# A two-layer graph network on one core: layer 2's features projected by node, its logits from GpSimd products and VectorE sums

### Which function is being tuned?

```python
h = maximum(layernorm(x), 0);  x = x + layer1(h, adj)      # 6 heads, q k v projections, mask, softmax, output projection
h = maximum(layernorm(x), 0);  x = x + layer2(h, adj)

def layer2(feat_in, ...):
    h = einsum('bnd,ade->bane', feat_in, W)                # 12 heads of 32
    th = tanh(h)
    attn_src = einsum('bane,aeo->bano', th, w_src)         # one number for each node and head
    attn_dst = einsum('bane,aeo->bano', th, w_dst)
    attn = attn_src + swapaxes(attn_dst, 2, 3)
    attn = where(attn >= 0, attn, 0.2 * attn)
    attn = softmax(where(~adj[:, None], -999.0, attn), axis=-1)
    out = elu(concat_heads(einsum('banm,bame->bane', attn, h) + b))
    gate = sigmoid(feat_in @ H_w.T + H_b)
    return gate * out + (1 - gate) * feat_in
```

### Which lines change?

Layer 2's features are projected by node: four products of 9 matmuls over 384 columns instead of three over 512. ScalarE only takes their tanh. VectorE adds the bias while it copies the features out of PSUM. The logits no longer come from TensorE: for three tiles GpSimd multiplies the tanh by both weight vectors (128x768), for the fourth VectorE does, and VectorE sums each head's 32 products. The largest and smallest destination logits are found in two steps, with two small transposes between them; four small transposes turn the source logits to rows, and one small matmul spreads the largest ones over the partitions. The destination exponentials are taken by node, so they and the features are no longer turned. The statistics of the next but one graph's layer norm move up into the second norm, GpSimd's `h + 1` moves behind the 12 steps, the fourth gate product moves ahead of the four spreading matmuls, and the weight vectors are loaded already repeated over the 128 partitions.

```diff
-        wsd_f = sb("wsd_f", [P, FC, ROWS])
+        bias_1 = sb("bias_1", [P, DH1])
+        wsd_f = sb("wsd_f", [P, 2, D])
+        ones_c = sb("ones_c", [P, 1])
...
+            def dot_product(b, t):
+                pool.wait_ge(th_ready, b * TT + t + 1)
+                settle(pool)
+                nc.gpsimd.tensor_tensor(prod[t], th[:, t].unsqueeze(1).to_broadcast([P, 2, D]), wsd_f[:],
+                                        ALU.mult).then_inc(prod_ready, 1)
...
+                for t in range(TT - 1):
+                    dot_product(b, t)
                 if more2:
                     root(b + 2, 0)
-                filled(pool, b, "norm2", TT - 1)
-                pool.wait_ge(resid_ready, (b + 1) * TT)
-                settle(pool)
-                for t in range(TT):
-                    nc.gpsimd.tensor_scalar(hn[:, t], hn[:, t], 1.0, 1.0, ALU.add, ALU.mult).then_inc(h2p_ready, 1)
...
                     norm1(b + 2)
                 for n in range(STEPS):
                         make_gate(b, n % TT)
                 if more:
                     add_bias(b + 1)
+                filled(pool, b, "norm2", TT - 1)
+                pool.wait_ge(resid_ready, (b + 1) * TT)
+                settle(pool)
+                for t in range(TT):
+                    nc.gpsimd.tensor_scalar(hn[:, t], hn[:, t], 1.0, 1.0, ALU.add, ALU.mult).then_inc(h2p_ready, 1)
+                if more:
                     for t in range(TT):
...
-                    filled(act, b, "feat", c)
-                    ps = bank_of(b, "feat", c)
-                    nc.scalar.activation(th[:, c], ps[:], ACT.Tanh).then_inc(th_ready, 1)
-                    mark_drained(nc.scalar.activation(feat[:, c], ps[:], ACT.Identity,
-                                                      bias=bias_c[:, 3 * NPAIR:3 * NPAIR + 1]), b, "feat", c)
-                act.wait_ge(logits_b_full, b + 1)
-                nc.scalar.activation(rows_b, acc[1][64:64 + ROWS], ACT.Copy).then_inc(logits_b_ready, 1)
-                act.wait_ge(gated, START + b * TT)
-                for t in range(TT):
-                    filled(act, b, "tok", t)
-                    mark_drained(nc.scalar.activation(h_tok[:, t], bank_of(b, "tok", t)[:, 0:D], ACT.Copy),
-                                 b, "tok", t)
-                act.wait_ge(dstat_step, b * 5 + 5)
-                nc.scalar.activation(uq_rows[0:NH1], dd_rows[DROW:ROWS], ACT.Exp)
-                nc.scalar.activation(uq_rows[DROW:ROWS], dd_rows[DROW:ROWS], ACT.Exp,
-                                     scale=LEAKY - 1.0).then_inc(rows_ready, 1)
+                for t in range(TT):
+                    filled(act, b, "feat", t)
+                    dst = th[:, t] if t < TT - 1 else acc[0][:, 0:D]
+                    nc.scalar.activation(dst, bank_of(b, "feat", t)[:, 0:D], ACT.Tanh).then_inc(th_ready, 1)
                 act.wait_ge(logits_used, b + 1)
-                nc.scalar.activation(r_full, x_rows, ACT.Exp, scale=1.0 - LEAKY)
-                nc.scalar.activation(r_rows[0:NH1], x_rows, ACT.Exp, scale=1.0 - LEAKY).then_inc(rows_ready, 1)
+                nc.scalar.activation(r_rows[0:NH1], x_rows, ACT.Exp, scale=1.0 - LEAKY)
+                nc.scalar.activation(r_full, x_rows, ACT.Exp, scale=1.0 - LEAKY).then_inc(rows_ready, 1)
+                drained(act, b, "top", 0)
+                nc.scalar.activation(uqT[:, :, 0:NH1], dd, ACT.Exp)
+                nc.scalar.activation(uqT[:, :, NH1:NDOT], dd, ACT.Exp, scale=LEAKY - 1.0).then_inc(uq_ready, 1)
                 tanh_gate(b, 0)
-                drained(act, b, "uq", 0)
...
+            def token_sum(b, t):
+                if t == 0:
+                    dve.wait_ge(gated, START + b * TT)
+                dve.wait_ge(th_ready, b * TT + t + 1)
+                settle(dve)
+                mark_drained(nc.vector.tensor_tensor(
+                    h_tok[:, t].rearrange("p (a e) -> p a e", a=NH1),
+                    bank_of(b, "feat", t)[:, 0:D].rearrange("p (a e) -> p a e", a=NH1),
+                    bias_1[:].unsqueeze(1).to_broadcast([P, NH1, DH1]), ALU.add), b, "feat", t)
+            def last_product(b):
+                nc.vector.tensor_tensor(prod[TT - 1], acc[0][:, 0:D].unsqueeze(1).to_broadcast([P, 2, D]),
+                                        wsd_f[:], ALU.mult).then_inc(last_prod_ready, 1)
+            def dot_sum(b, t):
+                if t < TT - 1:
+                    dve.wait_ge(prod_ready, b * (TT - 1) + t + 1)
+                else:
+                    dve.wait_ge(last_prod_ready, b + 1)
+                settle(dve)
+                nc.vector.tensor_reduce(dots[:, t], prod[t].rearrange("p k (a e) -> p (k a) e", a=NH1),
+                                        AX_X, ALU.add).then_inc(dots_ready, 1)
...
+                if more2:
+                    dve.wait_ge(x_loaded, 16 * (b + 2) + 16)
+                    tile_stats(b + 2, 0, 0)
                 shifts(b, 1, TT - 1)
+                if more2:
+                    for t in range(1, TT):
+                        tile_stats(b + 2, 0, t)
                 turned_low(b, 1, 0)
                 turned_low(b, 1, 1)
                 turned_low(b, 1, 2)
                 turned_low(b, 1, 3)
                 if more:
                     qk_low(b + 1, 0, "q")
+                if more2:
+                    for step in (mean, variance):
+                        for t in range(TT):
+                            step(b + 2, 0, t)
+                if more:
                     qk_low(b + 1, 1, "q")
...
+                token_sum(b, 0)
+                token_sum(b, 1)
+                dot_sum(b, 0)
+                token_sum(b, 2)
+                dot_sum(b, 1)
+                token_sum(b, 3)
+                last_product(b)
+                dot_sum(b, 2)
+                dot_sum(b, 3)
+                dve.wait_ge(dots_ready, (b + 1) * TT)
+                dst = dots[:, :, NH1:NDOT].rearrange("p t h -> p h t")
+                nc.vector.tensor_reduce(tops[:, 0], dst, AX_X, ALU.max)
+                nc.vector.tensor_reduce(tops[:, 1], dst, AX_X, ALU.min).then_inc(tops_ready, 1)
+                gate_sum(b, 0)
+                ps = bank_of(b, "top", 0)
+                dve.wait_ge(tops_turned, b + 1)
+                settle(dve)
+                nc.vector.tensor_reduce(dstat[:, 0:1], ps[0:NH1, 0:P], AX_X, ALU.max).then_inc(dstat_step, 1)
+                nc.vector.tensor_reduce(dstat[:, 1:2], ps[0:NH1, P:2 * P], AX_X, ALU.min).then_inc(dstat_step, 1)
+                dve.wait_ge(dstat_step, 3 * b + 2)
+                nc.vector.tensor_scalar(diag, ident_f[0:NH1, 0:NH1], dstat[:, 0:1], None,
+                                        ALU.mult).then_inc(diag_ready, 1)
+                nc.vector.tensor_tensor(dstat[:, 2:3], dstat[:, 0:1], dstat[:, 1:2],
+                                        ALU.subtract).then_inc(dstat_step, 1)
+                dve.wait_ge(dstat_step, 3 * b + 3)
+                dve.wait_ge(src_turned, b + 1)
+                nc.vector.tensor_scalar(x_rows, acc[1][0:NH1], dstat[:, 0:1], dstat[:, 2:3],
+                                        ALU.add, ALU.min).then_inc(logits_used, 1)
+                gate_sum(b, 1)
+                filled(dve, b, "top", 0)
+                mark_drained(nc.vector.tensor_tensor(
+                    dd, dots[:, :, NH1:NDOT], ps[:, 2 * P:2 * P + NH1].unsqueeze(1).to_broadcast([P, TT, NH1]),
+                    ALU.subtract), b, "top", 0)
                 if more2:
-                    norm1(b + 2)
...
-                dve.wait_ge(rows_ready, 2 * b + 2)
+                    for t in range(TT):
+                        shifts(b + 2, 0, t)
+                dve.wait_ge(rows_ready, b + 1)
                 nc.vector.tensor_tensor(r_rows[DROW:ROWS], r_full, r_rows[0:NH1].bitcast(F32),
                                         ALU.subtract).then_inc(rlo_ready, 1)
+                dve.wait_ge(uq_ready, b + 1)
+                settle(dve)
+                nc.vector.tensor_scalar(nqT[:], uqT[:, :, NH1:NDOT], -1.0, None, ALU.mult).then_inc(nq_ready, 1)
+                for g in range(NG):
+                    ins = nc.vector.tensor_copy(u_den[:, :, g, :, g], uqT[:, :, g * HG:(g + 1) * HG])
                 gate_sum(b, 2)
-                drained(dve, b, "uq", 0)
...
...
+            def turn_dots(b):
+                bank_free(pe, b, "top", 0)
+                pe.wait_ge(tops_ready, b + 1)
+                settle(pe)
+                for k in range(2):
+                    ins = nc.tensor.transpose(bank_of(b, "top", 0)[0:NH1, k * P:(k + 1) * P], tops[:, k], ident_f[:])
+                ins.then_inc(tops_turned, 1)
+                for t in range(TT):
+                    ins = nc.tensor.transpose(acc[1][0:NH1, t * P:(t + 1) * P], dots[:, t, 0:NH1], ident_f[:])
+                ins.then_inc(src_turned, 1)
+            def spread_top(b):
+                pe.wait_ge(diag_ready, b + 1)
+                settle(pe)
```

(141 more changed lines are left out.)

### What does the profiler show before the change?

One profiled execution on the slowest core, in us unless ns is written; L12 is line 12 of the kernel. 1 busy time (PEld: TensorE's weight loads), 2 busy tenths in 40 slices (PEclk: granted clock), 3 DMA queues, 4 the chain that ended last, 5 costly groups with the idle time before them and its releaser, 6 DMA issues.

```text
span 1713.0 us, 34026 instructions
## 1 busy us (share of the span) xinstructions
PE 1609.8 (94%) x12144; PEld 986.8 (58%) x12144; DVE 1319.9 (77%) x3129; ACT 1108.2 (65%) x2231; POOL 1086.3 (63%) x1351
## 2 busy tenths in 40 slices
PE   6799999999999999999999999999999999999985
PEld 4474656647465574655747566474655746556461
DVE  4778687786878868788786878868788787877857
ACT  2757576675767757576675767757677575766745
POOL 4557676675766756676575766756667576764746
PEclk9999999999999999999999999999999999999998
DMA  5010212101122120211202112120211202112101
GB/s 175 20 69 2 75 51 57 69 15 62 50 58 68 24 101 1 75 51 44 81 8 68 51 56 69 24 67 35 75 51 31 94 2 74 51 38 69 14 31 56
DMA packets 77925, 90.41 MB, mean 53 GB/s; under 512 B 38080, under 2 KB 73536, under 8 KB 73664
## 3 DMA queue, kind: packets, MB, share of 16 engines
q1 hardware_dynamic: 77760, 88.24, 16.3%
HBM read 66.99 MB, written 12.85 MB: 47 GB/s over the span
## 4 chain that ended last, share of the span: by engine, by line
PE 73%; DVE 13%; ACT 7%; issue 4%; POOL 2%; DMA 0%; SPq 0%; DVEq 0%; POOLq 0%
PE work L1162 16%; PE score L1162 14%; PE acc L1304 8%; PE acc L1251 8%; PE acc L1298 6%; PE score L1218 5%; PE work L1234 4%; ACT arena L620 4%; PE work L1298 3%; DVE stats L823 2%; DVE xres L896 2%; PE score L1177 2%; PE acc L1265 2%; DVE sm L870 1%; PE score L1273 1%
## 5 line engine op out<-in xcount | busy, mean ns | idle before, releaser
L462 POOL TENSOR_SCALAR arena<-arena,rinv 128x512 f32<-128x512 f32 x384 | 285.7, 761 | 170.0 <-DVE rinv L876 170.0
L620 ACT ACTIVATE arena<-sm,nmax 128x512 f32<-128x512 f32 x384 | 273.7, 715 | 141.8 <-DVE nmax L870 141.8
L870 DVE CUSTOM_DVE_ANT_0 sm<-score,mask 128x512 f32<-128x512 f32 x384 | 248.0, 687 | 67.1 <-PE score L1218 66.5
L499 POOL TENSOR_TENSOR arena<-arena,adjT 128x512 f32<-128x512 f32 x192 | 224.1, 1167 | 101.2 <-ACT arena L656 97.0
L469 POOL TENSOR_TENSOR rstd<-var,mhalf 128x1 f32<-128x1 f32 x128 | 68.7, 549 | 239.5 <-DVE var L832 239.5
L1304 PE MATMUL acc<-arena,u_den 128*3 128x512 f32 x1536 | 200.3, 592 | 0.0
L1251 PE MATMUL acc<-arena,v_tok 128*64 128x512 f32 x768 | 192.2, 608 | 0.4 <-ACT arena L626 0.4
L1234 PEld LDWEIGHTS work<-ident_f,arena 64*128 64x128 f32 x2560 | 99.6, 139 | 131.6 <-issue 78.0
L1234 PE MATMUL work<-ident_f,arena 64*128 64x64 f32 x2560 | 119.8, 229 | 39.9 <-ACT arena L626 28.8
L656 ACT ACTIVATE arena<-arena,uqT 128x512 f32<-128x512 f32 x192 | 138.9, 723 | 6.3
L923 DVE SCALAR_TENSOR_TENSOR arena<-arena,uqT,score 128x512 f32<-128x512 f32 x192 | 130.2, 742 | 14.4 <-PE acc L1304 14.4
(11 more groups left out here) (177 smaller groups left out, 4204.1 us busy)
## 6 DMA issues: line engine op xcount, KB each, us to landing
arena<-r_scratch SPq DMA_DIRECT2D x16, 1024.0 KB, 4.7
sm<-r_scratch SPq DMA_DIRECT2D x16, 1024.0 KB, 7.0
x_in<-in_x SPq DMA_DIRECT2D x16, 768.0 KB, 4.8
xb<-in_x SPq DMA_DIRECT2D x16, 768.0 KB, 4.5
out_x<-xres SPq DMA_DIRECT2D x64, 192.0 KB, 1.9
adj_u<-in_adj SPq DMA_DIRECT2D x16, 256.0 KB, 3.3
adjT<-adj_b SPq DMA_TRANSPOSE x64, 2.5
arena<-in_wk SPq DMA_DIRECT2D x1, 576.0 KB, 6.3
```

The costliest lines, as they stand in the source:

```text
L462: nc.gpsimd.tensor_scalar(pr, pr, rinv[:, p, t, i:i + 1], 1.0, ALU.mult, ALU.mult).then_inc(probs_ready, 1)
L499: nc.gpsimd.tensor_tensor(edge_at(n, HG - 1), t_ring[:, n % 2], adjT[:, n % TT], ALU.mult).then_inc(last_edge_ready, 1)
L620: nc.scalar.activation(probs[p % 2 * 2 + i][:, t], sm[:, n % NSM], ACT.Exp, scale=-1.0, bias=nmax[:, p, t, i:i + 1], accum_out=rsum[:, p, ...
L870: mark_drained(nc.vector.tensor_tensor_reduce(sm[:, n % NSM], bank_of(g, "s", p, t, i)[:], mask[:, t], 1.0, 3.0e38, ALU.add, ALU.min, nmax ...
```

### How fast was the old version?

| what | value |
| --- | --- |
| time, median of 3 runs | 1716.43 us (1715.45 to 1718.42) |
| profiled execution | 1715.14 us, span 1713.0 us |
| PE busy | 1609.8 us (94%) |
| VectorE (DVE) busy | 1319.9 us (77%) |
| ScalarE (ACT) busy | 1108.2 us (65%) |
| GpSimd (POOL) busy | 1086.3 us (63%) |
| chain that ended last | PE 73%, DVE 13%, ACT 7%, issue 4%, POOL 2% |
| data moved in the first of 40 slices | 175 GB/s |
| granted TensorE clock | 0.993 of full speed |

### What was predicted before the run?

TensorE was taken to bound the stretch, 46 us to go if it alone decided; a longer chain beside it left aggregation 0.8 us earlier, 13 us over 16 graphs, less 2 us at the start: 1705 us, range 1688 to 1725 us.

### Did it help?

The edit hardly moved the run time (+0.26%).

The changed kernel takes 1721.46 us (median of 11 runs, 1719.79 to 1722.97); the kernel before, on the same chip, 1717.66 us (11 runs). The ratio is 1.0026, 95% interval 1.0018 to 1.0035: slower by 3.8 us.

The account below looks back on a forecast made before the run.

Parts of the forecast that it names:

- TensorE bounds the stretch: From the projections through the turned exponentials TensorE runs without a gap; the first aggregation starts at 742.7 us.
- the projection costs the same either way: Layer 2's projection: three products of 2.11 us against four of 1.59 us.
- TensorE's saving: Per graph, 3.67 us of logits and turns go, 0.8 us of small turns and products return: 2.9 us.
- a longer chain through VectorE: After the features at 729.9 us: tanh, bias sum, last product, head sums to 734.0 us, extremes and small turns to 735.5 us.
- the last part of the sum: From small turns to first aggregation: rows, exponentials and low part to 738.2 us, first edge and aggregation at 741.9 us.
- GpSimd's late norm: Before GpSimd's first edge: the 2.59 us norm waits for VectorE's late shifts until about 737.3 us.
- The way to the other side: GpSimd and VectorE slow each other, first edge 2 us later, TensorE idles: about 1735 us; slower had chance 0.27.
- The 2 us for the larger constants at the start: At the kernel's start, loading 0.33 MB more weights costs 2 us.

### Why was the prediction wrong: freed TensorE work became two waits?

The forecast was 1705 us, faster, from 1688 to 1725 us. The change measured 1721.46 us against 1717.66 us, slower by a ratio of 1.0026 (1.0018 to 1.0035). The time lay in the range, the direction was wrong.

The main cause: TensorE gave up 34.3 us of work (busy 1609.8 to 1575.5 us) and took on 38.6 us of waits that the kernel before did not have. 20.1 us are for VectorE's head sums and extremes, ahead of the small transposes, in all 16 graphs; 18.5 us are for GpSimd's first edge, ahead of the first aggregation, in the 14 graphs in which GpSimd still has the layer norm of the next but one graph to do. Runs bear out both. With the norm moved out of GpSimd's way and nothing else changed, the kernel took 1715.75 us, 5.7 us less; with three quarters of the products and sums left out on top of that, 1691.24 us, another 24.5 us less.

Step by step, in one graph's stretch. The last transposed tile of the second norm comes at 720.92 us before and at 726.18 us after, so 5.26 us are taken off the times after:

- That TensorE bounds the stretch in the kernel before, and that the projection costs the same either way, held (6.49 us before, 6.34 after). The forecast put TensorE's saving at 2.9 us a graph; measured were 2.47 us in this stretch (21.76 to 19.29) and 34.3 / 16 = 2.1 us over the whole span.
- That a longer chain through VectorE uses up most of this held, and its first half was sized well. The forecast had VectorE's head sums end at 734.0 us and the extremes and small transposes at 735.5 us; measured were 733.9 us (737.36 + 1.80 - 5.26) and 735.4 us (740.41 + 0.27 - 5.26).
- The step that failed is the last part of the sum, from there to the first aggregation. The forecast gave the shifted rows, their exponentials and the low part 2.7 us, to rows spread at 738.2 us, as early as in the kernel before; they took 3.35 us, to 738.8 us (744.03 - 5.26). It had GpSimd's late norm start at 737.3 us, take 2.59 us as before, and the first aggregation start at 741.9 us, 0.8 us earlier than the 742.7 us of the kernel before. Measured, the norm started at 737.7 us (742.92 - 5.26) and took 3.12 us, and the aggregation started at 742.8 us (748.05 - 5.26). A late start by 0.36 us and a norm longer by 0.53 us are the whole 0.89 us between forecast and measurement, and more than the 0.8 us that were to be gained.
- The way to the other side that the forecast named, GpSimd and VectorE slowing each other, came in kind but not in size: it priced the first edge 2 us later and 1735 us, and the norm took 0.53 us longer.
- What lay behind the norm was missed, so even a norm of the forecast length would not have brought 1705 us. With the norm out of the way the first aggregation came 0.50 us earlier than in the kernel before, but the second one, which then waited for VectorE's edges, only 0.06 us: 5.7 us came back instead of the 12 us expected of that run. With VectorE's shifts done earlier, so that GpSimd was free in time but VectorE's chain to the rows grew by 0.46 us a graph, the kernel took 1722.33 us: no gain.
- The forecast counted the time by the first aggregation; in the runs it went with the second one, and the table shows it. After the change the second aggregation started 1.92 us after the first (748.05 to 749.97 us), against 1.74 us before (742.68 to 744.42 us), since GpSimd takes 1.9 us for each scaled tile and edge.
- The 2 us for the larger constants at the start are not settled. The first split of weights began 0.85 us later (11.31 instead of 10.46 us), but kernels that load the same constants reached their second graph's load anywhere from 98.1 to 101.7 us, so the start is not steady enough to tell.

First and second aggregation in this stretch, counted from the last transposed tile, and the time of a graph, all in us:

| kernel | first | second | a graph |
| --- | --- | --- | --- |
| before | 21.76 | 23.50 | 103.57 |
| changed | 21.87 | 23.79 | 103.79 |
| changed, GpSimd's norm moved into the steps | 21.26 | 23.44 | 103.45 |
| changed, VectorE's shifts moved ahead of the extremes | 21.75 | 23.92 | 103.94 |
| changed, norm moved, a quarter of the products and sums | 19.83 | 22.00 | 102.03 |

Against the kernel before, the second aggregation and the graph move together to within 0.1 us in all four; the first does not (21.75 and 21.76 us go with 103.94 and 103.57). So what the rest of the change did behind this stretch is worth no more than that 0.1 us a graph.

Why the norm took longer shows in its first tile, 1187 ns instead of 660 ns. It began at 742.92 us, and VectorE's low part of the rows, with two operands in SBUF, ran from 743.05 to 743.73 us beside it. With VectorE's shifts done earlier the norm was over before that operation began, and its four tiles took 2.58 us again. The delay also went the other way: a negation of VectorE took 0.39 us in the changed kernel and 0.71 us in the run with the norm moved, and in both it ended 0.04 us after the GpSimd instruction beside it (744.15 after 744.11 us, 740.56 after 740.52 us). The Trainium skill, in "SBUF — State Buffer", section "SBUF: two separate sides", says that VectorE and GpSimd share one pair of SBUF ports as "an exclusive lock, not a bandwidth split". These times agree with it; that the ports are what held the two engines up is not shown by a run. Nor is it shown why GpSimd's tile was the one delayed in the first case, where its recorded start is 0.13 us the earlier.

### What carries over to other kernels?

Work taken off the engine that is busy all the time pays only as far as the chain that now feeds it is short: look for the first instruction behind the freed work that waits for another engine, and add up every engine's path to it, to the last few tenths, and to the next such instruction too. In the kernel before, GpSimd's first edge was ready only 0.88 us ahead of TensorE, so freeing 2.47 us of TensorE's work could not bring more than that at the first aggregation while the edge came as late as before. When two engines must both arrive, taking one out of the way uncovers the other; 18.5 us of waits gave back 5.7. An independent job in front of a critical one in an engine's fixed order (here the norm of a later graph, held up by four small operations of VectorE) belongs behind it as soon as its own input comes late.

### What did the runs show of the hardware?

GpSimd and VectorE held each other up even in operations this small. A 128x384 GpSimd tile took 1187 ns instead of 660 ns beside one VectorE operation of 0.68 us, and 0.66 us again with that operation out of the way (2.58 us for four). A 128x48 VectorE operation took 0.39 or 0.71 us, each time until 0.04 us after the end of the GpSimd instruction beside it. A 12x12 VectorE operation took 0.55 us instead of 0.22 beside GpSimd's norm, until 0.02 us after the end of one of its tiles (742.86 after 742.84 us).
